# One block of a fused attention and feed-forward layer: V's gathers, the second adapter factor and the order of group 0's second half

## The chip, the cores and the metric

The program runs on the 8 cores of one Trainium2 chip, one row of the batch on each; the cores do not talk to each other. The metric is the device time of the slowest core in microseconds (us). On each core five engines work from queues of their own, each strictly in its order: TensorE (PE), VectorE (DVE), ScalarE (ACT), GpSimd (POOL), and SyncE (SP), which only issues transfers. They wait for each other on named counters (`ev(name)`): `wait_ge(ev(x), n)` stops an engine's queue until x has been raised n times.

## The reference

```
# per batch row b: x is 128 x 512
h  = x @ weight[adapter].T                          # an adapter's weight, chosen by an index
x1 = x + attention(h; 32 heads of 16, 8 key heads, causal) @ wo
q, k, v = x1 @ Wq.T, x1 @ Wk.T, x1 @ Wv.T           # 32 query heads of 128, 8 key heads
q, k = rope(rmsnorm(q)), rope(rmsnorm(k))
k_all = [512 cached keys, gathered by 16 pages of 32; the 128 new keys];  v_all likewise
o  = softmax(q k_all^T / sqrt(128), masked beyond the cached length) v_all @ Wo.T
A  = sum over 16 of gate * lora_A;   B = sum over 16 of gate * lora_B
y  = x1 + o @ kernel + bias + (o @ A.T) @ B.T + (o @ A_shared.T) @ B_shared.T
```

## The kernel before

The first phase (up to some 50 us) computes h, the first attention and x1, held transposed as `x1T`. The second phase runs over 8 groups; a group is one key head with its four query heads. For a group TensorE projects q (into bank b4) and k, v (into b5), transposes K and Q, makes the scores of four heads against 640 keys, transposes the probabilities in five chunks of 128 keys (`p2T`), multiplies them with V (`pv`, into b5) and with the group's part of Wo (`wo2`). Products that need full precision are made from a high and a low part of each operand: ScalarE copies the high part out of PSUM or SBUF (names with `_h`, `_high`), VectorE or GpSimd subtracts it from the original for the low part (`_l`, `_low`), and TensorE makes three products (high with high, low with high, high with low).

The work is interleaved by orders written out by hand, one function per engine and stage: `first_group`, `middle_group(i)`, `last_group`. While TensorE does group i, it also projects group i+1, transposes the cached keys of group i+1 (`cached_kT`) and rotates its queries. In the second half of group 0 the order before is:

- TensorE: `p2T` of chunks 0 to 2, `cached_kT(1)`, `x1_back` (transposes x1 into b3), half of the sum of the second factor (`factor_b_sum`, line 1244), then `pv` of chunk 0 (line 1411), with the other chunks, the second half of the sum, `q2T(1)`, `new_kT(1)` and the last `pv` behind it. Then the scores of group 1 follow (lines 1355, 1356, 1359).
- ScalarE: squares for the norm of q and k, V's high part (957), the high part of the cached keys (`cached_kT_high(1)`, 937), the high parts of the probabilities (`pT2_high`, 977) with the logarithm and the exponential of the norm (923, 930) between.
- VectorE: the softmax (`probabilities(0)`: maxima 663, reciprocals 671, scaling 675), the high part of the weight piece (2, 0) (`split_weight`, 575), the low part of the cached keys (653), the low part of probability chunk 0 (682), new V (579) and the key's rotation (`rope_k`, 622 and 623), the other chunks with the rotation of Q (`rope_q`, 589 and 591) and the key's scaling (`scale_k`, 632) between them, a second weight piece, Q's low part (637), the new key's low part (647).
- GpSimd: V's low part (`split_v`, 402), low parts of weight pieces (365), the sums that end the rotations (392 and 397), and the Newton steps of the norm (376 to 387).

The second adapter factor B is made in three steps: `factor_b` (line 1237) multiplies the loaded `lora_b` with a diagonal of the gate, `factor_b_out` copies the result from PSUM to `factor_parts`, `factor_b_sum` adds the parts up. The tile `lb` of `lora_b` is the tile `kern`, into which the feed-forward kernel is loaded afterwards. GpSimd also splits the four pieces of the first weight (`split_first_weight`, 358 and 359) and issues the gathers of K and V (321). SyncE's order is fixed as well: a load that waits holds all loads behind it.

Of the kernel before, what the change touches and what calls it, by code (L numbers as in the profile page):

```python
# [35 lines left out]
R2 = 4  # L36
# [34 lines left out]
def build_program(nc, I, out):  # L71
    ctx = ExitStack()
    with ctx:
# [189 lines left out]
        def sync_program(e):  # L263
# [24 lines left out]
            load_weight(0)  # L288
            e.wait_ge(ev("ld_k"), 16 * C)
            e.dma_start(lb[:, :, :], I["lora_b"]).then_inc(ev("ld_lb"), 16)  # L290

            e.wait_ge(ev("po_nr_x"), 2)
# [18 lines left out]
        def pool_program(e):  # L311
# [101 lines left out]
            e.wait_ge(ev("dv_inv_rows"), 2)  # L413
            for c in range(C // 2, C):
                split_first_weight(c)
            e.wait_ge(ev("ld_k"), 16 * C)
            gather_values(range(C))
            phase1_done(e)
            newton(0, KEY)
            newton(0, QUERIES)  # L420
            split_v(0)
            for i in range(GROUPS):
                if 2 <= i + 1 < GROUPS:
                    for c in pool_order(i + 1)[2:]:
                        split_weight(i + 1, c)
                if 0 < i < GROUPS - 1:
                    split_v(i)
                if i == 0:
                    split_weight(2, 0)
                elif i + 1 < GROUPS:  # L430
                    rope_q(i + 1)
                if i + 1 < GROUPS:
                    rope_k(i + 1)
                    newton(i + 1)
                if i == 0:
                    rope_q(1)
                if i + 2 < GROUPS:
                    for c in pool_order(i + 2)[1 if i == 0 else 0:2]:
                        split_weight(i + 2, c)
                elif i + 2 == GROUPS:  # L440
                    for c in range(C // 2):
                        kernel_low(c)
                    split_v(i + 1)
                    for c in range(C // 2, C):
                        kernel_low(c)

        def vector_program(e):
# [113 lines left out]
            def factor_aT_out():  # L561
                e.wait_ge(ev("pe_factor_aT"), 1)
                e.tensor_copy(a_eff[:, :, 0:RANK], b7[:, 0:C * RANK].rearrange("p (c r) -> p c r", r=RANK))\
                    .then_inc(ev("dv_factor_aT"), 1)

            def factor_b_out():
                e.wait_ge(ev("pe_factor_b"), 1)
                e.wait_ge(ev("pe_factor_aT"), 1)
                e.tensor_copy(factor_parts[:, :], b6).then_inc(ev("dv_factor_b"), 1)

# [164 lines left out]
            def first_group():  # L735
                probabilities(0)
                split_weight(2, 0)
                cached_kT_low(1)
                pT2_low(0, 0)
                new_v_low(1)  # L740
                rope_k(1)
                pT2_low(0, 1)

                rope_q(1)
                pT2_low(0, 2)
                pT2_low(0, 3)
                scale_k(1)
                pT2_low(0, 4)
                split_weight(2, 2)
                q2T_low(1)  # L750
                new_kT_low(1)
# [72 lines left out]
            rotate_first(1, 2)  # L824
            factor_b_out()
            first_group()
# [8 lines left out]
        def scalar_program(e):  # L835
# [41 lines left out]
            def x1T_high(half):  # L877
                e.wait_ge(ev("dv_x1T_sum"), half + 1)
                cols = slice(D // 2 * half, D // 2 * (half + 1))
                e.activation(flat(xT_h[:, :, :])[:, cols], x1T[:, cols], ACT.Copy).then_inc(ev("ac_x1T"), 1)  # L880

            def factor_b_sum_out():
# [120 lines left out]
            def first_group():  # L1003
# [3 lines left out]
                k_squares(1)  # L1007
                v_high(0)
                cached_kT_high(1)
                pT2_high(0, 0)  # L1010
                log_mean(1)
                rstd_guess(1)
                pT2_high(0, 1)
                pT2_high(0, 2)
                pT2_high(0, 3)
# [79 lines left out]
        def tensor_program(e):  # L1095
# [136 lines left out]
            def factor_b():  # L1232

                e.wait_ge(ev("ld_lb"), 16)
                e.wait_ge(ev("ac_t1"), STEPS - VECTOR_STEPS)
                for m in range(C):
                    last = e.matmul(b6[RANK * m:RANK * (m + 1), :], gate_diag[:, m, :], lb[:, m, :], start=True, stop=True)
                last.then_inc(ev("pe_factor_b"), 1)

            def factor_b_sum(half):  # L1240
                cols = slice(D // 2 * half, D // 2 * (half + 1))
                e.wait_ge(ev("dv_factor_b"), 1)
                e.wait_ge(ev("dv_kt"), 2)
# [119 lines left out]
            def p2T(i, c, heads=range(R2)):  # L1363
                n = KC * i + c
                t = pT2_bank(i, c)
                if n == 0:
                    e.wait_ge(ev("dv_factor_b"), 1)
                e.wait_ge(ev("dv_s2"), R2 * (i + 1))
# [31 lines left out]
            def pv(i, c):  # L1400
                n = KC * i + c
                if c == 0:
                    j = min(i + 2, GROUPS)
                    e.wait_ge(ev("dv_k_rope"), 2 * j)
                    e.wait_ge(ev("dv_vn"), j)
                    e.wait_ge(ev("po_vl"), i + 1)
                e.wait_ge(ev("ac_pt"), n + 1)
                for m, (v, p) in enumerate(pv_parts(i, c)):
                    if m == 2:
                        e.wait_ge(ev("dv_pt"), n + 1)  # L1410
# [73 lines left out]
            def first_group():  # L1484
# [15 lines left out]
                cached_kT(1)  # L1500

                x1_back()
                factor_b_sum(0)
                pv(0, 0)
                p2T(0, 3)
                pv(0, 1)
                p2T(0, 4)
                factor_b_sum(1)
# [77 lines left out]
            q2T_first(0)  # L1586
            factor_b()
            new_kT(0)
# [85 lines left out]
```

## Time and profile before

| what | value |
|---|---|
| three runs: lowest, median, highest | 204.8, 226.36, 227.31 us |
| the profiled execution: its time | 204.62 us |
| its span, on the slowest core (cores: 200.0 to 202.8) | 202.8 us |
| TensorE busy | 191.7 us (95%) |
| VectorE, ScalarE, GpSimd busy | 144.9 (71%), 117.6 (58%), 108.0 (53%) us |
| share of the chain that ended last: TensorE, ScalarE, transfers, VectorE, GpSimd | 82%, 6%, 6%, 2%, 1% |

Times in the profile are from the first instruction of the core. A row of the timeline has the start, the duration, the engine, the line of the kernel, the operation and its tiles (output, then inputs); an x and a number at its end say how many instructions are merged, and a bracket how long the engine was idle before and what ended that. Durations overlap a little: an engine begins an instruction before the one ahead has quite ended. TensorE writes one product of 32-bit operands as two passes, so the four products of line 1237 are eight instructions.

### The profile page before, as it was taken

The numbers are of one execution on the slowest core, as the hardware profiler recorded it, in microseconds if no ns is written. First come the engines' busy times: TensorE is split into PE (matmuls) and PEld (weight loads), VectorE is DVE, ScalarE is ACT, GpSimd is POOL, SyncE is SP. The second block draws the span as 40 slices with busy tenths as digits, with TensorE's granted clock in tenths as the row PEclk, the third lists the DMA queues.
The fourth block names the chain that finished last, engine by engine and source line by source line (L and its number), as shares of the span: only waits on it lengthen the run. The fifth ranks groups of instructions, "written<-read, shape, count | busy, mean of one in ns | idle before, by whom it ended". The sixth has DMA issues, their size and how long they took to land.

```text
span 202.8 us, 3574 instructions; the slowest of 8 cores (200.0 to 202.8 us)
## 1 busy us (share of the span) xinstructions
PE 191.7 (95%) x1121; PEld 153.4 (76%) x1121; DVE 144.9 (71%) x386; ACT 117.6 (58%) x351; POOL 108.0 (53%) x129
## 2 busy tenths in 40 slices
PE   7469999999996999999999999999999999999994
PEld 6369544598795697698689869868986986877993
DVE  1720498426987789787998798799879887868441
ACT  2111399606485679557757765775776579474400
POOL 4202563586208683893698189359818935570000
PEclk9879999999999999999999999999999999999999
DMA  5699999569999958144350805535000500500001
GB/s 104 195 288 340 304 346 324 187 212 261 262 289 334 318 221 288 43 191 162 148 204 14 303 11 200 167 145 191 19 0 6 200 0 3 179 29 2 3 0 52
DMA packets 6356, 33.19 MB, mean 164 GB/s; under 512 B 1313, under 2 KB 1825, under 8 KB 3778
## 3 DMA queue, kind: packets, MB, share of 16 engines
q1 hardware_dynamic: 4898, 27.72, 40.9%
q0 software_dynamic: 1440, 5.24, 8.2%
q8 instruction: 9, 0.15, 0.3%
q14 instruction: 9, 0.07, 0.1%
HBM read 32.70 MB, written 0.26 MB: 163 GB/s over the span
## 4 chain that ended last, share of the span: by engine, by line
PE 82%; ACT 6%; DMA 6%; DVE 2%; another core or an unknown queue 1%; POOL 1%; issue 1%; ACTq 0%
PE bank L1411 12%; PE pair L1427 10%; ACT p L865 6%; PE bank L1374 6%; PE pair L1359 5%; PE pair L1355 5%; PE pair L1356 5%; DMA lw<-in_adapters,rows 4%; PE bank L1283 3%; PE bank L1284 3%; PE bank L1287 3%; PE pair L1374 3%; PE bank L1205 2%; PE pair L1455 2%; PE pair L1143 2%; PE bank L1395 2%
## 5 line engine op out<-in xcount | busy, mean ns | idle before, releaser
L365 POOL TENSOR_TENSOR wg_l<-w_raw,wg_h 128x768 fp32r<-128x768 f32 x24 | 43.9, 1863 | 1.8 <-DVE wg_h L575 1.3
L969 ACT ACTIVATE prob<-prob,stats 128x640 f32<-128x640 f32 x32 | 26.6, 832 | 11.6 <-DVE stats L663 11.6
L663 DVE CUSTOM_DVE_ANT_0 prob<-pair,key_mask,stats 128x640 f32<-128x640 f32 x32 | 28.1, 878 | 5.8 <-PE pair L1359 5.8
L392 POOL TENSOR_TENSOR qk<-qk,qk_sin 128x512 f32<-128x512 f32 x7 | 8.9, 1279 | 28.1 <-DVE qk_sin L591 28.0
L1427 PE MATMUL pair<-wo_w,OT 128*128 128x512 f32 x48 | 21.6, 592 | 0.0
L1355 PE MATMUL pair<-KT_h,QT_h 128*128 128x320 f32 x64 | 20.4, 319 | 0.0
L1359 PE MATMUL pair<-KT_h,QT_l 128*128 128x320 f32 x64 | 19.9, 310 | 0.1
L1356 PE MATMUL pair<-KT_l,QT_h 128*128 128x320 f32 x64 | 19.8, 309 | 0.0
L977 ACT ACTIVATE PT_h<-bank 128x512 fp32r<-128x512 f32 x26 | 15.4, 598 | 5.9 <-PE bank L1374 5.9
L402 POOL TENSOR_TENSOR V_l<-v_raw,V_h 128x512 fp32r<-128x512 f32 x8 | 11.7, 1467 | 12.0 <-ACT V_h L957 12.0
L675 DVE TENSOR_SCALAR prob<-prob,stats 128x640 f32<-128x640 f32 (+2 forms) x33 | 17.9, 565 | 0.3
L682 DVE TENSOR_TENSOR PT_l<-bank,PT_h 128x512 fp32r<-128x512 f32 x26 | 17.3, 679 | 1.1 <-ACT PT_h L977 1.1
L1374 PE MATMUL bank<-consts,prob 128*128 128x128 f32 x104 | 15.4, 273 | 0.1
L1427 PEld LDWEIGHTS pair<-wo_w,OT 128*128 128x128 f32 x48 | 8.7, 190 | 8.6 <-issue 8.6
L1374 PEld LDWEIGHTS bank<-consts,prob 128*128 128x128 f32 x104 | 12.4, 140 | 1.6 <-issue 0.3
L865 ACT ACTIVATE p<-p,nm 128x128 f32<-128x128 f32 x32 | 12.3, 387 | 1.8 <-DVE nm L521 1.3
L1411 PE MATMUL bank<-PT_h,V_h 128*128 128x512 f32 x28 | 12.9, 459 | 0.5 <-DVE qk_sin L623 0.5
L1355 PEld LDWEIGHTS pair<-KT_h,QT_h 128*128 128x128 f32 x64 | 12.0, 188 | 1.4 <-issue 0.4
L1356 PEld LDWEIGHTS pair<-KT_l,QT_h 128*128 128x128 f32 x64 | 12.0, 188 | 0.8 <-issue 0.2
L1359 PEld LDWEIGHTS pair<-KT_h,QT_l 128*128 128x128 f32 x64 | 12.0, 188 | 0.4 <-DVE QT_l L637 0.4
L1283 PE MATMUL bank<-wg_h,xT_h 128*128 128x512 f32 x28 | 11.2, 399 | 0.0
L1411 PE MATMUL bank<-PT_l,V_h 128*128 128x512 f32 x28 | 11.1, 396 | 0.0
(227 smaller groups left out, 509.7 us busy)
## 6 DMA issues: line engine op xcount, KB each, us to landing
w_raw<-in_w_qkv SPq DMA_DIRECT2D x8, 1536.0 KB, 8.7
wo_w<-in_w_o SPq DMA_DIRECT2D x8, 1024.0 KB, 5.9
wa<-in_w_qkv SPq DMA_DIRECT2D x4, 384.0 KB, 9.5
la<-in_lora_a SPq DMA_DIRECT2D x1, 1024.0 KB, 12.3
wo<-in_w_o SPq DMA_DIRECT2D x1, 1024.0 KB, 21.0
kern<-in_lora_b SPq DMA_DIRECT2D x1, 1024.0 KB
kern<-in_ffn_kernel SPq DMA_DIRECT2D x1, 1024.0 KB
xT<-in_x_t SPq DMA_DIRECT2D x1, 256.0 KB, 3.2
```

The lines of the kernel that those rows point to most:

```text
L365: e.tensor_tensor(lo, raw, f32(hi), ALU.subtract).then_inc(ev("lo_w"), 1)
L663: e.tensor_tensor_reduce(out=prob[:, h, :].rearrange("p (a k) -> p a k", a=2), in0=pair[h % 2][:, :, 0:KEYS // 2], in1=key_mask[:, :].rear ...
L675: e.tensor_scalar(out=prob[:, h, keys], in0=prob[:, h, keys], scalar1=inv2[:, h:h + 1], scalar2=None, op0=ALU.mult).then_inc(ev("dv_norm"), 1)
L682: e.tensor_tensor(lo, pT2_bank(i, c), f32(hi), ALU.subtract)\
L865: e.activation(p1[n % 3][:, j, :], p1[n % 3][:, j, :], ACT.Exp, bias=nm1[n % 3][:, j:j + 1], scale=-1.0, accum_out=sum1[:, r, h:h + 1]).th ...
L969: e.activation(prob[:, h, :], prob[:, h, :], ACT.Exp, bias=nm2[:, h:h + 1], scale=-1.0, accum_out=sum2[:, h:h + 1]).then_inc(ev("ac_exp2"), 1)
L1355: e.matmul(o, QT_h[:, hc], KT_h[:, ks2], start=True, stop=False)
L1356: e.matmul(o, QT_h[:, hc], KT_l[:, ks2], start=False, stop=False)
L1359: last = e.matmul(o, QT_l[:, hc], KT_h[:, ks2], start=False, stop=True)
L1374: last = e.transpose(t[:, P * h:P * (h + 1)], prob[:, h, P * c:P * (c + 1)], ident)
L1411: last = e.matmul(b5, v, p, start=(c == 0 and m == 0), stop=(c == KC - 1 and m == 2))
L1427: last = e.matmul(wo2_bank(i), OT[:, P * h:P * (h + 1)], wo2_w[i % 2][:, h, :], start=(h == 0), stop=(h == R2 - 1))
```

## The change

On SyncE the load of `lora_b` waits for the first Newton step of group 0 (behind x1) instead of for K's gathers. On GpSimd V's four gathers are issued behind the third piece of the first weight instead of the fourth, and the low part of weight piece (2, 0) is made at the end of group 0's work instead of at its start. On TensorE `factor_b` moves from ahead of group 0 to behind `cached_kT(1)` and writes b1 instead of b6; the first half of `factor_b_sum` moves behind the `pv` of chunk 1; the first `pv` product no longer waits for V's low part, only the second does. The copy `factor_b_out` moves from VectorE to ScalarE, behind the probability chunk 1. VectorE's order in `first_group` changes, and ScalarE takes probability chunk 0 ahead of the cached keys.

```diff
--- before.py
+++ after.py
@@ -286,9 +286,8 @@
             load_weight(1)
             e.dma_start(wo1[:, :, :], I["w_o1"]).then_inc(ev("ld_wo1"), 16)
             load_weight(0)
-            e.wait_ge(ev("ld_k"), 16 * C)
+            e.wait_ge(ev("po_nr_x"), 1)
             e.dma_start(lb[:, :, :], I["lora_b"]).then_inc(ev("ld_lb"), 16)
-
             e.wait_ge(ev("po_nr_x"), 2)
             load_weight(2)
             load_output_weight(0)
@@ -411,10 +410,10 @@
             for c in range(C // 2):
                 split_first_weight(c)
             e.wait_ge(ev("dv_inv_rows"), 2)
-            for c in range(C // 2, C):
-                split_first_weight(c)
+            split_first_weight(C // 2)
             e.wait_ge(ev("ld_k"), 16 * C)
             gather_values(range(C))
+            split_first_weight(C // 2 + 1)
             phase1_done(e)
             newton(0, KEY)
             newton(0, QUERIES)
@@ -425,9 +424,7 @@
                         split_weight(i + 1, c)
                 if 0 < i < GROUPS - 1:
                     split_v(i)
-                if i == 0:
-                    split_weight(2, 0)
-                elif i + 1 < GROUPS:
+                if 0 < i < GROUPS - 1:
                     rope_q(i + 1)
                 if i + 1 < GROUPS:
                     rope_k(i + 1)
@@ -435,7 +432,7 @@
                 if i == 0:
                     rope_q(1)
                 if i + 2 < GROUPS:
-                    for c in pool_order(i + 2)[1 if i == 0 else 0:2]:
+                    for c in pool_order(i + 2)[0:2]:
                         split_weight(i + 2, c)
                 elif i + 2 == GROUPS:
                     for c in range(C // 2):
@@ -562,11 +559,6 @@
                 e.wait_ge(ev("pe_factor_aT"), 1)
                 e.tensor_copy(a_eff[:, :, 0:RANK], b7[:, 0:C * RANK].rearrange("p (c r) -> p c r", r=RANK))\
                     .then_inc(ev("dv_factor_aT"), 1)
-
-            def factor_b_out():
-                e.wait_ge(ev("pe_factor_b"), 1)
-                e.wait_ge(ev("pe_factor_aT"), 1)
-                e.tensor_copy(factor_parts[:, :], b6).then_inc(ev("dv_factor_b"), 1)
 
             def split_weight(g, c):
                 raw, hi, lo = weight_piece(g, c)
@@ -734,15 +726,15 @@
 
             def first_group():
                 probabilities(0)
-                split_weight(2, 0)
-                cached_kT_low(1)
-                pT2_low(0, 0)
                 new_v_low(1)
                 rope_k(1)
+                pT2_low(0, 0)
+                cached_kT_low(1)
                 pT2_low(0, 1)
 
                 rope_q(1)
                 pT2_low(0, 2)
+                split_weight(2, 0)
                 pT2_low(0, 3)
                 scale_k(1)
                 pT2_low(0, 4)
@@ -822,7 +814,6 @@
             new_kT_low(0)
             rotate_first(1, 1)
             rotate_first(1, 2)
-            factor_b_out()
             first_group()
             for i in range(1, GROUPS - 1):
                 middle_group(i)
@@ -878,6 +869,11 @@
                 e.wait_ge(ev("dv_x1T_sum"), half + 1)
                 cols = slice(D // 2 * half, D // 2 * (half + 1))
                 e.activation(flat(xT_h[:, :, :])[:, cols], x1T[:, cols], ACT.Copy).then_inc(ev("ac_x1T"), 1)
+
+            def factor_b_out():
+                e.wait_ge(ev("pe_factor_b"), 1)
+                e.wait_ge(ev("pe_factor_aT"), 1)
+                e.activation(factor_parts[:, :], b1, ACT.Copy).then_inc(ev("ac_factor_parts"), 1)
 
             def factor_b_sum_out():
                 e.wait_ge(ev("pe_factor_b_sum"), 2)
@@ -1006,11 +1002,12 @@
                 q_squares(1)
                 k_squares(1)
                 v_high(0)
+                pT2_high(0, 0)
                 cached_kT_high(1)
-                pT2_high(0, 0)
                 log_mean(1)
                 rstd_guess(1)
                 pT2_high(0, 1)
+                factor_b_out()
                 pT2_high(0, 2)
                 pT2_high(0, 3)
                 pT2_high(0, 4)
@@ -1232,14 +1229,14 @@
             def factor_b():
 
                 e.wait_ge(ev("ld_lb"), 16)
-                e.wait_ge(ev("ac_t1"), STEPS - VECTOR_STEPS)
+                e.wait_ge(ev("dv_s2"), R2 - 1)
                 for m in range(C):
-                    last = e.matmul(b6[RANK * m:RANK * (m + 1), :], gate_diag[:, m, :], lb[:, m, :], start=True, stop=True)
+                    last = e.matmul(b1[RANK * m:RANK * (m + 1), :], gate_diag[:, m, :], lb[:, m, :], start=True, stop=True)
                 last.then_inc(ev("pe_factor_b"), 1)
 
             def factor_b_sum(half):
                 cols = slice(D // 2 * half, D // 2 * (half + 1))
-                e.wait_ge(ev("dv_factor_b"), 1)
+                e.wait_ge(ev("ac_factor_parts"), 1)
                 e.wait_ge(ev("dv_kt"), 2)
                 e.matmul(b0[0:RANK, cols], rank_of_row, factor_parts[:, cols], start=True, stop=True)\
                     .then_inc(ev("pe_factor_b_sum"), 1)
@@ -1363,8 +1360,6 @@
             def p2T(i, c, heads=range(R2)):
                 n = KC * i + c
                 t = pT2_bank(i, c)
-                if n == 0:
-                    e.wait_ge(ev("dv_factor_b"), 1)
                 e.wait_ge(ev("dv_s2"), R2 * (i + 1))
                 if not own_place(i, c):
                     since(e, "dv_pt", n - 2)
@@ -1403,9 +1398,10 @@
                     j = min(i + 2, GROUPS)
                     e.wait_ge(ev("dv_k_rope"), 2 * j)
                     e.wait_ge(ev("dv_vn"), j)
-                    e.wait_ge(ev("po_vl"), i + 1)
                 e.wait_ge(ev("ac_pt"), n + 1)
                 for m, (v, p) in enumerate(pv_parts(i, c)):
+                    if (c, m) == (0, 1):
+                        e.wait_ge(ev("po_vl"), i + 1)
                     if m == 2:
                         e.wait_ge(ev("dv_pt"), n + 1)
                     last = e.matmul(b5, v, p, start=(c == 0 and m == 0), stop=(c == KC - 1 and m == 2))
@@ -1498,12 +1494,12 @@
                     for c in range(PT_PLACES):
                         p2T(0, c, heads)
                 cached_kT(1)
-
+                factor_b()
                 x1_back()
-                factor_b_sum(0)
                 pv(0, 0)
                 p2T(0, 3)
                 pv(0, 1)
+                factor_b_sum(0)
                 p2T(0, 4)
                 factor_b_sum(1)
                 pv(0, 2)
@@ -1584,7 +1580,6 @@
             proj_first()
             factor_aT()
             q2T_first(0)
-            factor_b()
             new_kT(0)
             first_group()
             for i in range(1, GROUPS - 1):
```

## Rows read from the trace of the kernel before

**Rows 1.** Busy time by stage: window, then PE, PEld, DVE, ACT, POOL; clock, DMA.

```profile
60.00:65.00 5.00, 3.43 (x25) 2.62 (x23) 3.25 (x9) 3.53 (x12) 3.67 (x4) 1.00 0.97 323
```

**Rows 2.** The chain that ended last: start, duration, engine, line.

```profile
50.59 1.00 PE bank L1237 x8
...
61.22 0.45 PE pair L1320 x4
61.69 0.61 ACT KT_h L937
62.32 0.69 DVE KT_l L653
63.01 0.59 DVE PT_l L682
63.92 0.29 DVE qk_sin L623
64.25 0.96 PE bank L1411 x3
...
66.80 0.55 PE pair L1244 x2
...
70.10 0.70 DVE QT_l L637
70.85 0.41 PE pair L1359
```

**Rows 3.** Timeline of PE, groups 0 and 1.

```profile
61.49 0.60 PE L1111 MATMUL pair<-consts,acc 128*128 128x128 f32 x4
...
76.09 0.39 PE L1283 MATMUL bank<-wg_h,xT_h 128*128 128x512 f32 x1
```

**Rows 4.** Timeline of DVE and PE at the start of group 0.

```profile
51.19 0.42 DVE L642 TENSOR_TENSOR QT_l<-pair,QT_h 128x256 fp32r<-128x256 f32 x1
...
51.66 0.41 PE L1355 MATMUL pair<-KT_h,QT_h 128*128 128x320 f32 x1
```

**Rows 5.** Timeline of ACT, then DVE, groups 0 and 1.

```profile
62.66 0.30 ACT L923 ACTIVATE stats<-stats,eps 128x5 f32<-128x5 f32 x1
...
63.10 0.58 ACT L977 ACTIVATE PT_h<-bank 128x512 fp32r<-128x512 f32 x1
...
60.62 0.56 DVE L575 CAST wg_h<-w_raw 128x768 fp32r<-128x768 f32 x1 [0.62 <-DMA w_raw<-in_w_qkv]
...
67.11 0.89 DVE L632 TENSOR_TENSOR qk<-qk,stats 128x128 f32<-128x128 f32 x1
...
68.52 0.55 DVE L575 CAST wg_h<-w_raw 128x768 fp32r<-128x768 f32 x1
...
73.88 1.19 DVE L675 TENSOR_SCALAR prob<-prob,stats 128x640 f32<-128x640 f32 x1
```

**Rows 6.** Timeline of POOL, groups 0 and 1.

```profile
61.16 1.27 POOL L402 TENSOR_TENSOR V_l<-v_raw,V_h 128x512 fp32r<-128x512 f32 x1 [8.22 <-ACT V_h L957]
...
64.82 0.20 POOL L376 TENSOR_SCALAR stats<-stats 128x5 f32<-128x5 f32 x1
...
66.57 1.28 POOL L392 TENSOR_TENSOR qk<-qk,qk_sin 128x512 f32<-128x512 f32 x1
69.15 5.57 POOL L365 TENSOR_TENSOR wg_l<-w_raw,wg_h 128x768 fp32r<-128x768 f32 x3 [1.29 <-DVE wg_h L575]
```

**Rows 7.** Timeline of DVE and POOL in group 2's second half.

```profile
101.97 1.86 DVE L632 TENSOR_TENSOR qk<-qk,stats 128x128 f32<-128x128 f32 x1
...
101.85 3.69 POOL L365 TENSOR_TENSOR wg_l<-w_raw,wg_h 128x768 fp32r<-128x768 f32 x2
```

**Rows 8.** Timeline of SP: when a load is issued.

```profile
51.07 0.33 SPq L270 DMA_DIRECT2D w_raw<-in_w_qkv  x1
```

**Rows 9.** DMA issues: count, KB each, us from issue to landing.

```profile
w_raw<-in_w_qkv SPq DMA_DIRECT2D x8, 1536.0 KB, 8.7
...
la<-in_lora_a SPq DMA_DIRECT2D x1, 1024.0 KB, 12.3
```

## The prediction, made before the change was run

> **What bounds the kernel now.** I read the busy time of each engine by stage first. TensorE is busy for nearly every microsecond from 30 us on, with one hole: in the stage from 60 to 65 us it works for 3.43 of 5.00 us [rows 1]. The reader should see that no other engine fills that stage either (DVE 3.25, ACT 3.53), so the hole is a chain that is handed from engine to engine and no engine's load. Then I read the chain of work that ended last, around the hole [rows 2]: four transposes of K for group 1 on TensorE (line 1320), ScalarE's copy of them (937), VectorE's remainder (653), one remainder of the probabilities (682), the key's rotation (623), and only then the first PV product (1411, at 64.25). Everything ahead of this and everything behind it is TensorE, so a microsecond gained in the hole is a microsecond at the end, unless something else is late in the same place.
>
> **Against which time.** The profiled execution took 204.62 us with a span of 202.8; the other 1.8 us lie outside the span and I leave them alone. The three runs shown are 204.8, 226.36 (the median) and 227.31. The sum holds for executions like the profiled one, whose time the lowest run repeats within 0.2.
>
> **The hole by TensorE alone.** The transposes of x1 (x1_back) start at 61.49 [rows 3], PV at 64.25: 2.76 us. In them TensorE does four transposes, 0.45 as for line 1320, and the first half of the factor's sum, 0.55 for the two passes of line 1244 [rows 2]. 2.76 - 0.45 - 0.55 = 1.76 us are idle. The change takes VectorE's work from between: PV(0,0) no longer stands behind the sum, which needs K's remainder, and the key's rotation no longer stands behind K's remainder, a probability remainder and a weight cast. With the products that make the factor (1.00 us, the x8 of line 1237 [rows 2]) now between the K transposes and x1_back, PV can start at 61.49 + 1.00 + 0.45 = 62.94. Its inputs are there: ScalarE copies the first probabilities ahead of K, when V's copy is done at about 61.0 (V's remainder on GpSimd starts at 61.16 and takes 1.27, to 62.43 [rows 6]; the first of the three products does not need it any more), and their VectorE remainder ends near 62.3. So TensorE gains 1.76 and takes up 1.00 that stood in front of group 0: net 0.76.
>
> **What the front gives back: nothing.** Removing 1.00 us of products ahead of group 0 would be a gain of its own if TensorE were the limit there. It is not: VectorE's remainder of Q runs from 51.19 to 51.61 and the first scores start at 51.66 behind it [rows 4]. The 0.68 us copy of the factor that leaves VectorE's queue there makes the softmax start sooner, but TensorE has a full queue of its own until 61.5, so this is worth zero; its cover is the projection of group 1.
>
> **What is late next: VectorE and GpSimd in each other's way.** The new order of VectorE's queue has to be followed to its end.
> K's copy stays at 61.69 (it waits for TensorE), its remainder at 62.32 [rows 2]. ScalarE then does the log, the exponential and the second probability copy, which starts 0.44 after the log [rows 5]: done at about 63.2. VectorE: remainder (0,1) at 63.23, the two products of Q's rotation from 63.83 at 0.60 each (line 682's 0.59 in [rows 2]), ending at 65.11, remainder (0,2) at 65.03, and at 65.62 the cast of weight piece (2,0), which before ran at 60.62, with GpSimd idle [rows 5].
> GpSimd adds the two parts of Q's rotation: in the trace 1.28 us, begun 1.75 after the first norm step [rows 6]. Those steps can begin near 62.9, so the sum waits for VectorE and runs from about 65.2 to 66.47. The cast falls inside it.
> What happens then is in the rows. The softmax scaling at 73.88 took 1.19 us and ended at 75.07 [rows 5], 0.35 after GpSimd's third piece ended (69.15 + 5.57 = 74.72 [rows 6]); unhindered it takes 0.55. The key's scaling (632), 128 columns, took 1.86 us in group 2 and ended at 103.83, 0.13 after GpSimd's first piece (101.85 + 3.69/2 = 103.70) [rows 7]; in group 0 it took 0.89, until 0.15 after GpSimd's sum. So VectorE's operations from SBUF to SBUF stand still until GpSimd's instruction is over, and those that read PSUM do not.
> For the cast itself no row shows it held. Its bounds are 0.55, its own row at 68.52 [rows 5], and a wait to GpSimd's end plus 0.42 (0.35 x 768/640, an estimate from line 675). I take the second, because line 675 is the nearer row: it too runs from SBUF to SBUF, and with GpSimd at work; at 68.52 GpSimd was idle. Then the cast ends at 66.89 and not at 66.17. With the first bound each step below comes 0.42 earlier, and the gain is 0.57 where I shall find 0.15.
> The Trainium skill ("SBUF — State Buffer", section "SBUF: two separate sides") states that VectorE and GpSimd share one pair of ports, an exclusive lock for a whole instruction, which a copy or cast in a fast mode also takes. By that rule the cast is held, and the sum is the smaller of the two just given; no run here has yet shown a cast that waits.
> The rest follows from the order. GpSimd's low part of piece (2,0) waits for the cast and starts 0.08 behind it: 66.97, for 5.57/3 = 1.86, to 68.83. VectorE does remainder (0,3) at 66.81 and comes to the key's scaling at 67.41: held to 68.83 + 0.13 = 68.96. Remainder (0,4) starts at 68.88, the cast of (2,2) at 69.48 (0.55), Q's remainder at 69.95 instead of 70.10 [rows 2], and ends at 70.65. TensorE has its Q transposes out by 68.4, but its key transpose waits for the key's scaling, the last PV for remainder (0,4), and the third score product of group 1 for Q's remainder: 70.71 against 70.85 [rows 2]. Of 0.76, **0.15 is left**.
>
> **Group 1.** GpSimd's other three pieces start after the cast of (2,2), near 70.1, and take 5.57 plus about 0.3 for a softmax scaling that slips in between: 76.0, where before they ended at 74.72. TensorE wants the last one at 76.09 [rows 3] - 0.15 = 75.94. A tie: 0 to 0.1 of cost, taken as zero, up to 0.4 if GpSimd is held once more. V's remainder follows at once, so the second scaling is held as the first was before; the last scaling still comes out 0.1 to 0.2 earlier.
>
> **The transfers.** The gathers of V move from behind the fourth first-weight piece to behind the third, some 2.7 us (a cast and a subtraction). Nobody waits for V now, so this is worth zero; on GpSimd's queue the fourth piece is moved behind four gathers and ends when the gathers ended before, ahead of the first norm step and of its use in the projection of group 1. It costs up to 0.4 if it laps over VectorE's remainder of x1, which reads SBUF alone; I take zero, as the order of the same five jobs is all that changes there. The second factor's load leaves its place behind K's gathers and is issued just ahead of weight 2's, at the latest at 51.07 [rows 8]. It is used at 61.5. By the like load of the first factor, 12.3 us [rows 9], it lands at up to 63.4; but that one shared the chip's start with four others, this one has only V's last gathers beside it and 1 MB to move, so I take "in time". Weight 2, which landed at 60.6 (its cast waited 0.62 for it [rows 5]), now stands behind that 1 MB in its queue; it is wanted at 65.6, so 5 us cover it, and past them each microsecond costs one. SP's queue then holds the kernel weight, weight 3 and output weight 1 until the factor is made, near 62.6. Weight 3 is first cast in the second half of group 1 and the other two are used later still: some 15 us of cover, against 8.7 for a weight's load [rows 9].
>
> **Sum.** 204.62 - 0.15 = **204.47 us**, no change that a measurement can tell (about 2% is what one of this kernel can).
>
> **Rivals.**
> 1. *The full gain.* VectorE isn't held, or the cast slips in before GpSimd's sum. For it: in group 0 before, the scaling lost 0.6 us only, and TensorE took no harm. Against it: the later groups, in four of which line 632 takes 1.86 or 1.87, as in [rows 7]. It gives 204.62 - 0.76 = 203.86.
> 2. *The factor's load is late*, the other side. TensorE's in-order queue stands at the factor's products with x1_back and all PVs behind them, and ScalarE's copy of the factor holds the probability copies. It decides from 61.5 on; the key's scaling hides the first 0.65 (TensorE would be done at 68.35 and waits to 69.0). Landing at 63.4: 1.9 - 0.65 = 1.25 more, 205.7. Beyond 2% it needs a landing after 66.
> 3. *The change does not do what it says for V*, since the gathers may be paced by their own descriptors: no other time than the forecast, as V's landing is covered either way.
>
> **How the numbers follow.** Forecast 0.62 (with the tie in group 1 going either way, 204.1 to 204.9), full gain 0.20, late factor 0.12, anything else 0.06. The range takes in the full gain with 0.4 below it for two executions that differ, and most of the late factor: **203.4 to 205.6**. Of these cases almost nothing passes 2%: faster 0.02, same 0.95, slower 0.03.
>
> **What would show it.** In the trace after: no idle TensorE before line 1244 or the first PV, PV(0,0) near 62.9 on this core's clock; the cast of (2,0) stretched to over 1 us and the key's scaling of group 1 to about 1.5; line 1328 waiting for it, idle 0.5 or so; GpSimd's low pieces one after another till 76. If the scaling takes 0.3, rival 1 holds; if TensorE waits at the factor's products, rival 2. I am wrong if the stages before 50 us move, or if the groups from 2 on change length.

## The result, and the profile after

| | before | after |
|---|---|---|
| median of all runs beside each other | 215.58 us (204.06, 204.8, 226.36, 227.31) | 207.64 us (206.09, 207.03, 208.25, 225.2) |
| the profiled execution: time; span of its slowest core | 204.62; 202.8 | 207.03; 205.2 |

The ratio after to before is **1.0131**, 95% interval 1.0083 to 1.0179. (Runs of 221 us and more, in which the cores of a die show a lower granted clock, are left out of this and every ratio below, as are three runs of the kernel before at 206.65 to 206.97.) The kernel became 1.3% slower where 0.07% faster was forecast; 204.47 was forecast and the range ended at 205.6.

**How the two traces are laid side by side.** The slowest core of after (core 4) was late before it reached anything that the change touches: from 10 to 20 us its granted clock is 0.52, on the slowest core of before 0.88, and the reciprocal of the first softmax (line 530, before 533) starts at 38.47 and not at 36.89. The 1.58 us between the two are more than half of the 2.4 by which the profiled spans differ, and nothing that was changed stands ahead of them: on the other seven cores of after that reciprocal starts at 33.7 to 36.2, inside the 32.6 to 36.9 of before. I take them as chance. So I count from that reciprocal. On the cores that wait for nothing unusual (0, 1, 4, 6 and 7 of before, 1, 3, 4 and 7 of after):

| us after the reciprocal | before | after | forecast of the change |
|---|---|---|---|
| first scores of group 0 | 14.77 | 14.77 | 0 |
| PV of chunk 0 | 27.36 | 26.07 | -1.31; came -1.29 |
| first scores of group 1 | 33.28 | 33.02 | -0.15, by their third product; came -0.26 (the third product: -0.21) |
| first output product in group 1's stage (`wo2` of group 0) | 43.00 | 43.81 | about -0.15; came **+0.81** |
| last instruction | 165.9 | 166.7 | -0.15; came **+0.8** |

The other cores of before lose time too, each in another way. On cores 2 and 3 the granted clock is 0.81 from 30 to 34 us, and the first scores come 15.50 and 15.27 after the reciprocal. On core 5 VectorE's cast of piece (2, 0) waits 3.87 us for weight 2, TensorE stands idle, and the last instruction comes at 169.4:

```profile
59.57 0.56 DVE L575 CAST wg_h<-w_raw 128x768 fp32r<-128x768 f32 x1 [3.87 <-DMA w_raw<-in_w_qkv]
```

The later cast of after waits on none of its eight cores, a gain that the forecast did not count. It did not show in the time, as core 5's reciprocal is early (32.59) and the core ends at 202.0.

The hole is closed as planned. In the stage that answers to [rows 1] (the columns are the same) TensorE is now busy for all of the 5 us:

```profile
61.58:66.58 5.00, 5.00 (x38) 3.41 (x37) 3.87 (x8) 4.50 (x12) 2.94 (x8) 1.00 0.59 213
```

The timeline of TensorE answers to [rows 3]: the factor's products (1234) and the transposes of x1 (1108) fill the hole, PV follows (1407), the key's transpose waits for the key's scaling, the third score product for Q's remainder, and, new, a transpose of probabilities for a softmax scaling (667). From the first scores of group 1 on the two traces keep within 0.05 us of each other up to this transpose; by the output product after is 1.07 behind.

```profile
63.13 1.07 PE L1234 MATMUL pair<-kern,gate_diag 128*32 128x512 f32 x8
64.13 0.66 PE L1108 MATMUL pair<-consts,acc 128*128 128x128 f32 x4
64.54 0.48 PE L1407 MATMUL bank<-PT_h,V_h 128*128 128x512 f32 x1
...
70.65 0.30 PE L1325 MATMUL bank<-consts,qk 128*128 128x128 f32 x1 [0.31 <-DVE qk L624]
...
72.22 0.41 PE L1356 MATMUL pair<-KT_h,QT_l 128*128 128x320 f32 x1 [0.27 <-DVE QT_l L629]
...
80.78 0.79 PE L1369 MATMUL pair<-consts,prob 128*128 128x128 f32 x2 [0.54 <-DVE prob L667]
82.28 1.88 PE L1423 MATMUL pair<-wo_w,OT 128*128 128x512 f32 x4
```

Where the 0.8 us come from is in two engines' timelines beside each other. VectorE, which answers to [rows 5]: the cast of piece (2, 0), a remainder of the probabilities, the key's scaling, the first softmax scaling of group 1 and the next maximum.

```profile
67.18 1.25 DVE L567 CAST wg_h<-w_raw 128x768 fp32r<-128x768 f32 x1
68.36 0.68 DVE L674 TENSOR_TENSOR PT_l<-bank,PT_h 128x512 fp32r<-128x512 f32 x1
68.96 1.54 DVE L624 TENSOR_TENSOR qk<-qk,stats 128x128 f32<-128x128 f32 x1
...
75.25 2.21 DVE L667 TENSOR_SCALAR prob<-prob,stats 128x640 f32<-128x640 f32 x1
77.38 0.87 DVE L655 CUSTOM_DVE_ANT_0 prob<-pair,key_mask,stats 128x640 f32<-128x640 f32 x1
```

GpSimd, which answers to [rows 6]: the sum for Q, the low part of (2, 0), then the second and third of the three other low parts, which follow each other without a break from 71.65 on (5.46 in all).

```profile
66.75 1.27 POOL L391 TENSOR_TENSOR qk<-qk,qk_sin 128x512 f32<-128x512 f32 x1 [0.68 <-DVE qk_sin L583]
68.51 1.84 POOL L364 TENSOR_TENSOR wg_l<-w_raw,wg_h 128x768 fp32r<-128x768 f32 x1 [0.49 <-DVE wg_h L567]
73.44 1.85 POOL L364 TENSOR_TENSOR wg_l<-w_raw,wg_h 128x768 fp32r<-128x768 f32 x1
75.25 1.85 POOL L364 TENSOR_TENSOR wg_l<-w_raw,wg_h 128x768 fp32r<-128x768 f32 x1
77.07 1.54 POOL L401 TENSOR_TENSOR V_l<-v_raw,V_h 128x512 fp32r<-128x512 f32 x1
```

Three VectorE rows end a little behind a GpSimd row: the cast at 68.43, 0.41 behind Q's sum; the key's scaling at 70.50, 0.15 behind the low part of (2, 0); the softmax scaling at 77.46, 0.36 behind the third piece. That scaling and the third piece have the same start, 75.25, and GpSimd's went first. Before, the scaling came to VectorE in the middle of the last piece and lost 0.64 [rows 5, 6]; now it comes as a piece ends, and loses the whole next one, 1.66. What queues behind it on VectorE (two maxima, three scalings) moves with it, and TensorE stands at the probabilities.

**The second loss is on some of the cores only.** On cores 0, 2, 5 and 6 the first scores come 15.35 to 16.06 after the reciprocal instead of 14.77, and the last instruction at 167.3 to 169.2. Core 0, timeline of GpSimd, then VectorE's remainder of x1, then TensorE:

```profile
38.99 0.97 POOL L320 DMA_INDIRECT v_raw<-in_v_rows,rows  x1 [1.65 <-DMA k_raw<-in_k_rows,rows]
...
42.74 0.94 POOL L320 DMA_INDIRECT v_raw<-in_v_rows,rows  x1 [0.30 <-issue]
43.69 0.83 POOL L357 CAST wg_h<-w_raw 128x768 fp32r<-128x768 f32 x1
44.60 1.81 POOL L358 TENSOR_TENSOR wg_l<-w_raw,wg_h 128x768 fp32r<-128x768 f32 x1
...
44.98 2.04 DVE L551 TENSOR_TENSOR xT_l<-acc,xT_h 128x256 fp32r<-128x256 f32 x2
...
48.21 0.44 PE L1305 MATMUL pair<-consts,qk 128*128 128x128 f32 x2 [1.09 <-DVE qk L602]
```

GpSimd waits 1.65 us for K's last gather, and now the fourth piece of the first weight stands behind that wait and four gathers of V. Its subtraction (358) reaches 46.41, and the remainder of x1 takes 2.04 us instead of 0.75. The four cores that are hit are the four on which GpSimd waited over 1 us for K (1.04 to 1.65); on the others it waited 0.28 or not at all. On core 4 it is a near miss:

```profile
47.91 1.82 POOL L358 TENSOR_TENSOR wg_l<-w_raw,wg_h 128x768 fp32r<-128x768 f32 x1
...
49.78 0.75 DVE L551 TENSOR_TENSOR xT_l<-acc,xT_h 128x256 fp32r<-128x256 f32 x2
```

The transfers that moved gave nothing away. The DMA issues answer to [rows 9] (last figure: us from issue to landing): the second factor is there 6.5 us after its issue at 50.61, some 6 us ahead of its use at 63.13.

```profile
w_raw<-in_w_qkv SPq DMA_DIRECT2D x8, 1536.0 KB, 8.9
...
kern<-in_lora_b SPq DMA_DIRECT2D x1, 1024.0 KB, 6.5
```

### The profile page after: what moved, and what is told of

Same layout as the page of the kernel before. It is cut to its first block, busy times and chain, and to the rows that moved or that the text cites. A ratio compares the mean times of both kernels' runs of the same rounds, so it can differ in the third digit from the quotient of the medians.

```text
span 205.2 us, 3567 instructions; the slowest of 8 cores (201.0 to 205.2 us)
## 1 busy us (share of the span) xinstructions
PE 194.4 (95%) x1121; PEld 156.2 (76%) x1121; DVE 146.8 (72%) x385; ACT 118.1 (58%) x352; POOL 108.1 (53%) x129
## 4 chain that ended last, share of the span: by engine, by line
PE 76%; DVE 7%; ACT 7%; DMA 6%; issue 2%; POOL 1%; DVEq 0%
PE bank L1407 10%; PE pair L1423 10%; PE bank L1369 5%; ACT p L856 5%; DMA lw<-in_adapters,rows 5%; PE pair L1356 4%; PE pair L1352 4%; PE pair L1353 4%; PE pair L1369 3%; PE bank L1280 3%; PE bank L1281 3%; PE bank L1284 3%; PE pair L1140 2%; PE pair L1124 2%; PE bank L1202 2%
## 5 line engine op out<-in xcount | busy, mean ns | idle before, releaser
L667 DVE TENSOR_SCALAR prob<-prob,stats 128x640 f32<-128x640 f32 (+2 forms) x33 | 18.9, 596 | 0.3
L1124 PE MATMUL pair<-xT,lw 128*128 128x128 f32 x32 | 7.0, 408 | 4.7 <-DMA lw<-in_adapters,rows 4.7
```

What stands on the lines that cost most here:

```text
L667: e.tensor_scalar(out=prob[:, h, keys], in0=prob[:, h, keys], scalar1=inv2[:, h:h + 1], scalar2=None, op0=ALU.mult).then_inc(ev("dv_norm"), 1)
```

## The experiments

The theory: two waits of VectorE for GpSimd, one in group 1 on every core, one in front on cores whose K lands late. The rivals: the moved loads; the new order as such; the early clock alone, with no step of the change to blame. "Tail" is the time from the reciprocal to the last instruction, 165.9 before and 166.7 after on the cores of the table. The kernels before ran beside each batch at 204.41, 204.88 and 205.61 us (median of all runs).

**1. The fourth piece back in its place** (from after):

```diff
-            split_first_weight(C // 2)
+            for c in range(C // 2, C):
+                split_first_weight(c)
             e.wait_ge(ev("ld_k"), 16 * C)
             gather_values(range(C))
-            split_first_weight(C // 2 + 1)
```

> The measure is the tail of each core: from the reciprocal that ends the first softmax to the end of its span. It was 165.9 us before on the cores that lost nothing on the way, 166.7 after, and 167.3 to 169.2 after on the four cores whose low part of x1 took 1.3 to 2.0 us. Undone here: the fourth first-weight piece is split ahead of V's gathers again. Theory (VectorE and GpSimd wait for each other in two places, at the x1 remainder and at the first softmax scaling of group 1): no x1 remainder longer than 0.8 us on any core, first scores 14.8 us behind the reciprocal on all of them, tail 166.7 on all; the first scaling of group 1 still takes about 2.2. Rival A (the time goes to the transfers that the change moved): V lands later again, tails stay spread as after. Rival B (no step of the kernel, only the clock's luck in the first 25 us): no tail differs from after.

Measured: 206.37 us, ratio **1.0067** (1.002 to 1.0114). The remainder of x1 takes 0.75 and the first scores stand at 14.77 on all eight cores; the tail is 166.7 to 166.9 on each. So the front wait goes with this move, and the other 0.8 us are untouched, which the early clock alone would not give.

**2. The moved load back in its place** (from after):

```diff
-            e.wait_ge(ev("po_nr_x"), 1)
+            e.wait_ge(ev("ld_k"), 16 * C)
             e.dma_start(lb[:, :, :], I["lora_b"]).then_inc(ev("ld_lb"), 16)
```

> Undone here: the load of the second factor is issued behind K's gathers again, at about 39 us instead of 50. Theory: nothing of the slowdown goes; tails as after (166.7, and longer where the x1 remainder is long). Rival A (transfers): the factor no longer stands ahead of weight 2, and the tail comes back to 165.9.

Measured: a single run left, 206.07 us, no interval. The trace decides: tail 166.9 on the three cores without a front wait, the scaling 2.21 us, the remainder of x1 still 1.26 to 2.36 on the other five. The load is not the cause.

**3. The first scaling of group 1 one maximum later** (from after):

```diff
                 inverse2(i, 0)
-                norm2(i, 0)
+                if i != 1:
+                    norm2(i, 0)
                 max2(i, 2)
+                if i == 1:
+                    norm2(i, 0)
```

> Only the order of VectorE's softmax in group 1 is changed, against after: its first scaling goes behind the third head's maximum. Theory: the maximum, which reads PSUM, runs while GpSimd makes the last low piece; the scaling waits some 1.2 us instead of 2.2, the fourth maximum comes 0.8 us earlier than after, and the tail of a core without a long x1 remainder is 165.8 to 166.2 instead of 166.7. Rivals A and B: 166.7.

Measured: a single run left, 205.42 us, no interval. Core 5, GpSimd and then VectorE: the scaling comes in the middle of the last piece and lasts until 0.35 behind its end at 75.04.

```profile
69.58 5.46 POOL L364 TENSOR_TENSOR wg_l<-w_raw,wg_h 128x768 fp32r<-128x768 f32 x3 [1.30 <-DVE wg_h L567]
...
74.12 1.27 DVE L667 TENSOR_SCALAR prob<-prob,stats 128x640 f32<-128x640 f32 x1
```

From the scores of group 1 to the output product it is 9.99 us, after 10.79 (before 9.72), the tail 166.0 to 166.2 on cores with no front wait or one of 0.1. The 0.8 us are this instruction's.

**4. Both mended** (the edits of 1 and 3):

> Against after: the fourth first-weight piece ahead of V's gathers, and the first scaling of group 1 behind the third maximum. Theory (two port waits, which add): first scores 14.8 us behind the reciprocal on every core, first scores of group 1 at 33.0, tail 165.9 to 166.1 on all eight; the time as before within 0.3%. If something else of the change costs time too, tails stay above 166.5 or are spread.

Measured: 204.97 us, ratio **1.0001** (0.9968 to 1.0034); tail 165.9 to 166.1 on all eight cores. The two waits together are the whole loss that can be measured. What then remains of the change is worth nothing on the clean cores: the scores of group 1 come 0.25 earlier, and group 1 gives 0.27 back (9.99 against 9.72).

**5. The low part of (2, 0) back at the start of GpSimd's work, the cast ahead of it** (from after; VectorE's part of the edit):

```diff
                 rope_k(1)
+                split_weight(2, 0)
                 pT2_low(0, 0)
...
                 pT2_low(0, 2)
-                split_weight(2, 0)
                 pT2_low(0, 3)
```

> Moved here: the cast of weight piece (2,0) on VectorE to behind the key's rotation, and its low part on GpSimd back to the start of group 0's work; all else as after. Theory: the low pieces of weight 2 end about 1 us earlier, the first scaling of group 1 takes at most 1.3 us instead of 2.2, the key's scaling 0.3 to 0.9 instead of 1.54, and the tail of a core without a long x1 remainder is 165.0 to 165.4 (before 165.9, after 166.7). The long x1 remainders stay. If weight 2 lands after the cast's new place, VectorE waits for it, up to 1 us. Rival A (transfers): tail 166.7 as after. Rival B: no tail differs from after.

Measured: a single run left, 204.85 us, no interval. On core 4 the scaling is back at 1.20 and scores to output product at 9.73, but the scores of group 1 come at 33.03, no earlier than in after, and the tail is 165.7, which missed what I expected by 0.3 and more. The long remainders of x1 stay, as expected (0.95 to 2.36 on five cores). VectorE's timeline there shows the price: the early cast stands still for weight 2, and the second one loses 0.5.

```profile
61.12 0.56 DVE L569 CAST wg_h<-w_raw 128x768 fp32r<-128x768 f32 x1 [1.06 <-DMA w_raw<-in_w_qkv]
...
66.58 1.06 DVE L569 CAST wg_h<-w_raw 128x768 fp32r<-128x768 f32 x1
...
72.50 1.20 DVE L669 TENSOR_SCALAR prob<-prob,stats 128x640 f32<-128x640 f32 x1
```

So here the cover that I gave weight 2 (5 us) was needed: with the cast at its earlier place the load is 0.7 to 1.1 us late on three cores.

**6. The gathers' move alone** (from before, the edit of 1 the other way round):

> The kernel before with one part of the change alone: V's four gathers issued behind the third piece of the first weight instead of the fourth. Theory (the front collision belongs to this move and to nothing else in the change): on cores where K's last gather lands early VectorE's remainder of x1 takes 0.75 us, the first scores start 14.77 after the reciprocal of the first softmax and the rest of the kernel after it takes 165.9, as in the kernel before; on cores where it lands late the remainder takes 1.3 to 3.2 us and the rest 166.4 to 170; the first softmax scaling of group 1 takes 1.19 us everywhere. Ratio against the kernel before 1.000 to 1.012. Rival (the front collision needs the second factor's products gone from the front as well, or K's late landing is caused by the moved load): the remainder takes 0.75 on all eight cores and the ratio is 1.000.

Measured: ratio 1.0027 (0.9993 to 1.0062), remainder of x1 1.26 to 2.52 us on four cores (on a fifth, core 1, the fourth piece is so late that it meets later operations and holds the norm steps), tails up to 171.3, beyond the 170 that I expected; scaling 1.2 everywhere. Core 0, GpSimd and VectorE:

```profile
41.01 0.97 POOL L321 DMA_INDIRECT v_raw<-in_v_rows,rows  x1 [2.40 <-DMA k_raw<-in_k_rows,rows]
...
46.62 1.88 POOL L359 TENSOR_TENSOR wg_l<-w_raw,wg_h 128x768 fp32r<-128x768 f32 x1
...
46.26 2.52 DVE L554 TENSOR_TENSOR xT_l<-acc,xT_h 128x256 fp32r<-128x256 f32 x2
```

The wait arises from this part by itself. It costs less at the end than on its cores, since here K is latest on a core that is early: on core 1 the reciprocal is at 33.26, 3.2 us ahead of cores 5 to 7, and 171.3 behind it ends at 204.6, where those end at 202.4 to 202.6.

**7. The new order alone** (from before: factor, loads and gathers stay; the low part of (2, 0) ahead of Q's sum, the cast ahead of the key's scaling; ScalarE's order and TensorE's places of PV and of the factor's sum as in the change). VectorE's part:

```diff
                 probabilities(0)
-                split_weight(2, 0)
-                cached_kT_low(1)
-                pT2_low(0, 0)
                 new_v_low(1)
                 rope_k(1)
+                pT2_low(0, 0)
+                cached_kT_low(1)
                 pT2_low(0, 1)
-
+                split_weight(2, 0)
+                scale_k(1)
                 rope_q(1)
...
-                scale_k(1)
```

> The kernel before with the second half of group 0 in a new order alone: the factor's products and its copy stay in front of group 0, where TensorE waits for VectorE anyway, and so do all loads and gathers. VectorE casts piece (2,0) and scales the key between remainder (0,1) and Q's rotation, and GpSimd makes the low part of (2,0) between the norm steps and Q's sum. Theory: the products of 1.0 us no longer stand in the hole and no VectorE operation waits for the port for more than 0.5 us; first scores of group 1 at 32.0 to 32.6 instead of 33.3, first scaling of group 1 at most 1.5 us, tail 164.7 to 165.3 on every core, the time 0.3 to 0.6% below before. If the factor's products cost nothing in the hole, it is no better than 165.7.

Measured: 204.29 us, ratio **0.9965** (0.9935 to 0.9994), better than the kernel before; PV of chunk 0 at 24.95, 1.1 earlier than in after, without the factor's products ahead of it; scores of group 1 at 32.7 to 32.96, tail 165.3 to 165.7, some 0.4 short of what I expected. On core 5 TensorE waits for GpSimd's sum of Q, which stands behind the low part:

```profile
66.84 0.63 PE L1298 MATMUL pair<-consts,qk 128*128 128x128 f32 x4 [0.36 <-POOL qk L392]
```

**8. The same with the low part of (2, 0) behind Q's sum:**

> As the version with the low part of (2,0) ahead of Q's sum, but with it behind the sum, as in the changed kernel. Theory: Q's sum is ready 1 us earlier, but the cast of (2,2) or the last low pieces come later: first scores of group 1 at 31.8 to 32.8, then the first scaling of group 1 waits for the last low piece again, 1.5 to 2.3 us, and group 1 takes 10.0 to 10.8 instead of 9.7 from its first scores to its output product; tail 164.9 to 165.8. If the port does not decide, it is the faster of the two.

Measured: two runs left, 205.58 and 205.65 us, no interval. The scores of group 1 come earliest (32.2 to 32.4 on cores without a front wait), and all of it is lost again: scores to output product 11.24, tail 166.3 to 166.6, a miss. Core 5: VectorE's cast is held by one piece, the scaling by another; the third piece starts at 72.20, one hundredth behind the scaling.

```profile
66.64 1.88 DVE L573 CAST wg_h<-w_raw 128x768 fp32r<-128x768 f32 x1
...
72.19 2.21 DVE L673 TENSOR_SCALAR prob<-prob,stats 128x640 f32<-128x640 f32 x1
...
66.25 1.84 POOL L365 TENSOR_TENSOR wg_l<-w_raw,wg_h 128x768 fp32r<-128x768 f32 x1
...
72.20 1.85 POOL L365 TENSOR_TENSOR wg_l<-w_raw,wg_h 128x768 fp32r<-128x768 f32 x1
```

**9. As 8, with the scaling one maximum later** (the edit of 3):

> The kernel before with the new order in the second half of group 0 and the low piece (2, 0) behind the query's sum, and with the first softmax scaling of group 1 one maximum later. Theory (only the lost boundary between two low pieces kept the order's gain from arriving): scores of group 1 start 32.2 to 32.4 after the reciprocal of the first softmax, the scaling takes about 1.3 us instead of 2.2, from those scores to the first output product 10.0 us instead of 11.2, the rest of the kernel 165.1 to 165.3 on cores without a wait in front, against 165.9 for the kernel before: ratio 0.994 to 0.998. Rival (TensorE is held in group 1 by the low pieces themselves, which end at 23.5 after the first scores, later than in the kernel before): from scores to output product stays above 10.7 and the rest at 166 or more.

Measured: 204.32 us, ratio 0.9959 (0.9913 to 1.0006); scaling 1.24 to 1.28, scores to output product 10.42 (expected 10.0, a miss by 0.4), tail 165.5 on most cores (expected 165.1 to 165.3). The 0.4 are not a wait for the probabilities: on core 5 TensorE's third score product stands 0.64 for Q's remainder, behind the cast that is held by one piece (1.87), where in experiment 3 it stands 0.27; from that product on the two kernels take the same time, 9.25 us. The collision at the scaling made 8 slow. With it gone the order is worth about 0.4%, by this way, whose interval just includes nothing, or by 7, whose interval just excludes it.

**10. The changed kernel again:**

> The changed kernel once more, beside the others. Theory: tail 166.7 on the cores whose x1 remainder takes 0.75, up to 170 on the others, of which there are two to five; the time 0.4 to 1.5% above before.

Measured: no run left, so no ratio. The trace shows the same steps on every core: scaling 2.21, scores to output product 10.80, the remainder of x1 1.5 to 3.2 us on five cores. On core 0, whose first scores come only 0.1 late, the tail is 166.8.

## Why the prediction was wrong, point by point

- **The hole and the front's nothing: right.** PV moved by 1.29 (1.31 forecast); on clean cores the first scores did not move.
- **VectorE and GpSimd in each other's way: right in group 0.** The cast ended 0.41 behind Q's sum (0.42 forecast), the key's scaling 0.15 behind the low part (0.13), and of 0.76 there was 0.21 left by the third score product (0.26 by the first scores), not 0.15. The Trainium skill ("SBUF — State Buffer", section "SBUF: two separate sides") says that VectorE and GpSimd share a pair of ports, which a VectorE operation takes if it runs in a fast mode with two ports or, against a GpSimd operation that reads SBUF, if both its inputs lie in SBUF, and that whichever engine starts first has the pair for its whole instruction while the other blocks fully. The three held operations of the trace (1.25, 1.54, 2.21) agree, as does the row of line 674 at 68.36, which reads PSUM for one input and keeps its 0.68 beside GpSimd's piece at 68.51.
- **Group 1: the step that failed first.** I let a scaling "slip in" between pieces and called what followed "a tie", "0 to 0.1 of cost, taken as zero, up to 0.4 if GpSimd is held once more". I had the pieces' start right (33.2 after the reciprocal), and priced the wrong side: GpSimd being held, while VectorE was. No scaling slipped in: the pieces took 5.46 without a break, not 5.57 and some 0.3. My own rows had the rule: the scaling lasts until 0.35 behind a piece. Only the place of its start had to be followed, and against the reciprocal the change moves the pieces by +0.9 us and the scaling by -0.2, from the middle of the last piece to the end of the second. The term was +1.02 of VectorE (2.21 - 1.19) and +1.07 of TensorE, taken as zero; experiments 3 and 4 show it.
- **The transfers: the step that failed second.** "It costs up to 0.4 if it laps over VectorE's remainder of x1 ... I take zero, as the order of the same five jobs is all that changes". The job that comes last had changed, from a gather to a subtraction, which can hold VectorE, and it now stands behind a wait for K that differs from core to core (none to 1.65 us). It measured 0.6 to 1.3 us, by the first scores, on the four cores of after; experiments 1 and 6 show it. The second factor, weight 2 and V were hidden, as forecast (experiment 2).
- **The rivals.** None came; this was the "anything else" that had a chance of 0.06. The other side that I named was a late load; it was a collision that I had priced and set to zero, in two places.
- **The size.** Part of it is luck. Of the 2.4 us between the profiled spans 1.58 are the late start of core 4, ahead of the change, and 0.8 are group 1's (0.4% of 204); the front wait adds nothing there, since core 4 had none. Without the late start the slowest core would be core 6, with both waits and a fall of its clock behind the front one, at 204.0 against 202.8: 0.6%. What the front wait is worth over many runs is less sure than what it is on its cores. The ratios 1.0131 and 1.0067 differ by some 0.6%, chance included, and their intervals allow from none to more than 1%; experiment 6 alone gives 0.3%, with an interval that includes none. Which cores are hit differs from run to run, and why K's gather lands late on some of them stays open.

## What to carry to other kernels

When an operation is moved, write down for each engine that it can hold, or be held by, what stands at its new time, and price a tie at a whole instruction of the other engine. Follow a moved job on the core where the transfer ahead of it lands last, and ask what kind of job is now the last in the queue, not whether the queue has the same jobs. Lay two traces side by side from an event ahead of the change, stage by stage: a gain that is given back later shows there and not in the total.

## What the runs showed of the hardware

- **A VectorE operation that came just as one GpSimd piece followed another got no turn between them.** In the changed kernel and in experiment 8 the scaling and the third piece start within 0.01 us of each other, and the scaling waits for the whole piece (2.21 of which 0.55 are its own). An operation that had waited since 101.97 got in between two pieces near 103.70 [rows 7].
- **A short idle time of TensorE can cost its clock, and need not.** On core 6 of after, TensorE is busy for 0.66 of 2 us and the granted clock then falls to 0.50, the level of 1.2 GHz; from scores to PV it took 12.86 us instead of 11.30. Windows of core 6 (columns as in [rows 1]):

```profile
48.00:50.00 2.00, 0.66 (x5) 0.31 (x4) 1.86 (x8) 1.45 (x9) 0.88 (x3) 1.00 1.00 309
...
52.00:54.00 2.00, 2.00 (x9) 1.86 (x9) 0.89 (x2) 0.21 (x1) 0.00 (x0) 0.50 0.94 244
```

Ahead of PV I saw the fall only on cores with a wait in front, and not on all of these; it cost 1.2 to 2.4 us where it came. Core 5 of before, without a wait in front, has it behind the wait for weight 2:

```profile
58.00:60.00 2.00, 0.00 (x0) 0.00 (x0) 0.43 (x1) 1.84 (x5) 0.12 (x1) 1.00 0.97 340
...
62.00:64.00 2.00, 2.00 (x6) 1.60 (x7) 2.00 (x4) 0.00 (x0) 1.50 (x8) 0.50 1.12 335
```

Windows of core 0 of after, busy for 0.55 of 2 us, where the clock stays at 1.00; what decides it stays open.

```profile
47.00:49.00 2.00, 0.55 (x4) 0.20 (x3) 1.91 (x8) 0.97 (x7) 1.14 (x5) 1.00 1.23 270
...
51.00:53.00 2.00, 2.00 (x14) 1.77 (x13) 1.68 (x5) 0.99 (x2) 0.00 (x0) 1.00 1.04 403
```
